# Gate and up weights as whole rows by halves of the contraction, small loads from ScalarE's queue

## The chip, the cores and the metric

The kernel runs on one Trainium2 chip, on all 8 of its cores, each with its own two of the 16 batches and with all the weights. The metric is the device time of the slowest core, in microseconds (us).

## The reference

One layer of cross attention and one of a feed-forward network, both with a residual, in float32. Each batch has 128 rows of 256:

```python
x = x + xattn(layernorm(x), ctx, ctx, Wc, bc)      # 16 heads of 16 in 4 groups, ctx (128, 64)
x = x + ffn(layernorm(x), w_router, w_gate, w_up, w_down, amplitudes, expert_scale, shared_*)

# xattn: softmax(q k^T / 4) v for each head, k = v = ctx of the head's group, then @ Wc.T + bc
# ffn:
probs = softmax(xt @ w_router)                     # 128 experts
topk_p, topk_idx = top_k(probs, 4)
basis = silu((xt @ w_gate).reshape(T, 8, 128)) * (xt @ w_up).reshape(T, 8, 128)
p = amplitudes[..., 0] ** 2 + amplitudes[..., 1] ** 2
mix = p / (p.sum(-1) + EPS)                        # (128, 8)
out = sum over the 4 chosen experts of topk_w * expert_scale * (mix @ basis) @ w_down
out = out + (silu(xt @ shared_w_gate) * (xt @ shared_w_up)) @ shared_w_down
```

`w_gate` and `w_up` are (256, 1024): 256 is the contraction, 1024 are 8 bases of 128. `Wc` is (256, 256).

## The kernel before

Each core takes two batches, n = 0 and 1, of 128 rows, one row to a partition. The order of the work on each engine is written out by hand, and semaphores tie the engines together; an instruction that waits holds up everything behind it on its engine.

**Loads.** SyncE issues all of them, in this order (lines 300 to 315): `rows` of batch 0, `ctx_sb`, `wc_sb`, `rows` of batch 1, `bias_bc` (one row of the bias, read for each of the 128 partitions), four pieces of the weights, the router, the shared gate and up, `amp`, `escale`, and the down weights. `w_all` holds 2560 columns for each of the two halves of the contraction (`KC` = 2, 128 rows each). Its pieces 0 to 3 are gate's first 512 columns, up's first 512, gate's second, up's second, each for both halves of the contraction: 128 partitions by 2 rows by 512 values, so 256 runs of 2 KB. Piece 4 is the shared weights.

**Attention.** TensorE begins with 18 matmuls on constants (`keep_warm`, line 657), and its queue goes on with `mean_projection` (line 664), which waits for `wc_sb`; then come the transposes of keys and queries, the scores for the maxima (line 706), whose maxima VectorE takes (`maxima`, line 1055), and the scores proper (line 735). VectorE prepares the queries in parts (`q_hi`, `q_lo`, lines 1016 and 1022), and GpSimd copies some of them (`q_again`, line 358).

**The weights** are each split into two float32r parts, `w_hi` (a rounded copy) and `w_lo` (what is left). ScalarE makes `w_hi` of piece 0 (line 540) after `evacuate_qT(0, 1)` and ahead of `evacuate_wcT` and `evacuate_q_max_first`. GpSimd makes, after its last `q_again`, in one row: `w_lo` of piece 0, `w_hi` and `w_lo` of piece 1, `w_hi` and `w_lo` of piece 2 (lines 363 and 368), and later `w_lo` of piece 3, whose `w_hi` is ScalarE's. VectorE has the `w_lo` of piece 4. Each works on 1024 values in a partition.

**Small loads.** VectorE squares `amp` (line 1193, `square_amplitudes`) after `maxima(1, 2)` and ahead of `reciprocal(0, 0)` and `maxima(1, 3)`; it waits there for `amp` and `escale`. `bias_statistics` (line 1218) waits for `bias_bc` ahead of `maxima(1, 0)`.

**The wide matmuls.** `wide` (line 819) multiplies three pairs of parts into one bank for one half c of the contraction. `gate`, `up` and `up_quarter` are called for (n, half of the columns, c), and wait at c = 0 for the `w_lo` of their piece, the only one that they read. TensorE's order has them from `up(0, 0, 0)` on, mixed with the end of the attention and the routing: `up(0, 0, 0)`, `gate(0, 0, 0)`, `gate(0, 1, 0)`, and then `gate(0, 0, 1)` as the first with c = 1.

Of the kernel before, what the change touches and what calls it, by code (L numbers as in the profile page):

```python
# [23 lines left out]
F32 = mybir.dt.float32  # L24
# [5 lines left out]
P = 128  # L30
# [14 lines left out]
def build(nc, x, ctx_in, wc, bc, w_router, w_gate, w_up, w_down, amplitudes, expert_scale,  # L45
# [8 lines left out]
    KC = D // P  # L54
# [4 lines left out]
    HALF_K = K // 2  # L59
    W = 512  # L60

    G0, U0, G1, U1, SH = 0, W, 2 * W, 3 * W, 4 * W
    WCOLS = 5 * W
    CONSTS = 4 * B

    with ExitStack() as stack:
        def sb(name, shape, dt=F32):
            return stack.enter_context(nc.sbuf_tensor(name, shape, dt))

        def sem(name):  # L70
            return stack.enter_context(nc.semaphore(name))
# [4 lines left out]
        def sems(name):  # L76
            return [sem(f"{name}{n}") for n in range(B)]
# [12 lines left out]
        bias_bc = sb("bias_bc", [P, D])  # L90
        bias_stats = sb("bias_stats", [P, 6])
        bias_mean = sb("bias_mean", [P, 2])
        wc_sb = sb("wc_sb", [P, KC, D])
# [7 lines left out]
        w_all = sb("w_all", [P, KC, WCOLS])  # L101
        w_hi = sb("w_hi", [P, KC, WCOLS], F32R)
        w_lo = sb("w_lo", [P, KC, WCOLS], F32R)
        amp = sb("amp", [P, K, 2])
# [5 lines left out]
        escale = sb("escale", [P, 1])  # L110
# [4 lines left out]
        ctx_sb = sb("ctx_sb", [P, B, DC])  # L115
# [78 lines left out]
        x_loaded, ctx_loaded, wc_loaded, bias_loaded = sems("x_loaded"), sem("ctx_loaded"), sem("wc_loaded"), sem("bias_loaded")  # L194
        amp_loaded, router_loaded, down_loaded = sem("amp_loaded"), sem("router_loaded"), sem("down_loaded")
        w_loaded = [sem(f"w_loaded{i}") for i in range(5)]
# [8 lines left out]
        w_lo_done = [sem(f"w_lo_done{i}") for i in range(5)]  # L205
# [31 lines left out]
        out_stored = sems("out_stored")  # L237

        block = stack.enter_context(nc.Block())
        PIECES = (G0, U0, G1, U1, SH)  # L240

        def piece(t, i):
            return t[:, :, PIECES[i]:PIECES[i] + W]

        def half_of(t, h):

# [28 lines left out]
        def ffn_bank(n, what, half=0):  # L275
            return ps_ffn[ORDER.index((n, what, half)) % len(ps_ffn)]
# [21 lines left out]
        @block.sync  # L298
        def _(sp):
            sp.dma_start(rows[:, 0, :], x[0]).then_inc(x_loaded[0], 16)  # L300
            sp.dma_start(ctx_sb[:, :, :], ctx_in.rearrange("b t d -> t b d")).then_inc(ctx_loaded, 16)
            sp.dma_start(wc_sb[:, :, :], wc.rearrange("(m p) d -> p m d", p=P)).then_inc(wc_loaded, 16)
            sp.dma_start(rows[:, 1, :], x[1]).then_inc(x_loaded[1], 16)
            sp.dma_start(bias_bc[:, :], bc.partition_broadcast(P)).then_inc(bias_loaded, 16)
            for i, (src, half) in enumerate(((w_gate, 0), (w_up, 0), (w_gate, 1), (w_up, 1))):
                sp.dma_start(piece(w_all, i), src.rearrange("(c p) n -> p c n", p=P)[:, :, half * W:(half + 1) * W]  # L306
                             ).then_inc(w_loaded[i], 16)
            sp.dma_start(router_sb[:, :, :], w_router.rearrange("(c p) n -> p c n", p=P)).then_inc(router_loaded, 16)  # L308
            sp.dma_start(w_all[:, :, SH:SH + SI], shared_gate.rearrange("(c p) n -> p c n", p=P)).then_inc(w_loaded[4], 16)  # L309
            sp.dma_start(w_all[:, :, SH + SI:SH + 2 * SI], shared_up.rearrange("(c p) n -> p c n", p=P)  # L310
                         ).then_inc(w_loaded[4], 16)
            sp.dma_start(amp[:, :, :], amplitudes).then_inc(amp_loaded, 16)  # L312
            sp.dma_start(escale[:, :], expert_scale.rearrange("(e a) -> e a", a=1)).then_inc(amp_loaded, 16)
            sp.dma_start(down_sb[:, 0, :], w_down).then_inc(down_loaded, 16)
            sp.dma_start(down_sb[:, 1:3, :], shared_down.rearrange("(c p) n -> p c n", p=P)).then_inc(down_loaded, 16)
            for n in range(B):
                sp.wait_ge(out_done, n + 1)
                sp.dma_start(out[n], out_sb[n][:, :]).then_inc(out_stored[n], 16)
            for n in range(B):
                sp.wait_ge(out_stored[n], 16)  # L320

        @block.gpsimd
        def _(pool):
# [36 lines left out]

            def weight_hi(i):
                pool.wait_ge(w_loaded[i], 16)
                nc.gpsimd.tensor_tensor(piece(w_hi, i), piece(w_all, i), nc.const_aps.tensor(1.0, [P, KC, W], F32),  # L363
                                        ALU.mult).then_inc(w_hi_done[i], 1)

            def weight_lo(i):
# [78 lines left out]
        def _(act):  # L445
            def round_constants():
                act.wait_ge(ident_made, 1)
                nc.scalar.activation(ident_r[:, :], ident_f[:, :], ACT.Copy).then_inc(const_made, 1)
# [135 lines left out]
            def evacuate_zT(n):  # L584
                act.wait_ge(zT_ps, n + 1)
                nc.scalar.activation(zT[n][:, :], ps_z[n][:, 0:S], ACT.Copy).then_inc(zT_done, 1)

            round_constants()
            k_hi(1)
            k_hi(0)  # L590
# [62 lines left out]
        def _(pe):  # L653
# [162 lines left out]
            def wide(n, what, half, col, c, width=W):  # L816

                for i, (l, r) in enumerate(((yT_hi, w_hi), (yT_hi, w_lo), (yT_lo, w_hi))):
                    t = nc.tensor.matmul(ffn_bank(n, what, half)[:, 0:width], l[n][:, c, :], r[:, c, col:col + width],  # L819
                                         start=(c == 0 and i == 0), stop=(c == KC - 1 and i == 2))  # L820
                return t

            def gate(n, half, c):
                if c == 0:
                    bank_read(pe, n, "gate", half)
                    pe.wait_ge(y_lo_done, n + 1)
                    pe.wait_ge(w_lo_done[2 * half], 1)
                t = wide(n, "gate", half, (G0, G1)[half], c)
                if c == KC - 1:
                    t.then_inc(gate_ps[n], 1)  # L830

            def up(n, half, c):
                if c == 0:
                    bank_read(pe, n, "up", half)
                    pe.wait_ge(y_lo_done, n + 1)
                    pe.wait_ge(w_lo_done[2 * half + 1], 1)
                t = wide(n, "up", half, (U0, U1)[half], c)
                if c == KC - 1:
                    t.then_inc(up_ps[n], HALF_K)

            def up_quarter(n, i, c):

                if c == 0:
                    bank_read(pe, n, "up", 1 + i)
                    pe.wait_ge(y_lo_done, n + 1)
                    pe.wait_ge(w_lo_done[3], 1)
                t = wide(n, "up", 1 + i, U1 + i * (W // 2), c, W // 2)
                if c == KC - 1:
                    t.then_inc(up_ps[n], HALF_K // 2)

            def shared_in(n, c):
                if c == 0:
                    bank_read(pe, n, "shared")
                    pe.wait_ge(y_lo_done, n + 1)
                    pe.wait_ge(w_lo_done[4], 1)
                t = wide(n, "shared", 0, SH, c)
                if c == KC - 1:
                    t.then_inc(shared_ps, 1)
# [509 lines left out]
```

## Time and profile before

| | us |
|---|---|
| median of 3 runs | 58.01 |
| lowest, highest | 57.66, 58.66 |
| span of the profiled execution, slowest core (1) | 55.9 |
| spans of the eight cores | 52.9 to 55.9 |
| the profiled execution's own device time | not listed |

The span runs from a core's first to its last instruction in one profiled execution. On the slowest core TensorE's matmuls are busy for 43.9 us (79%), VectorE 38.2 (68%), ScalarE 28.8 (51%), GpSimd 27.8 (50%). The chain that ended last is, in shares of the span, TensorE 37%, SyncE's queue 19%, VectorE 19% and DMA 14%. In the rows below PE is TensorE, DVE VectorE, ACT ScalarE, POOL GpSimd and SPq SyncE's queue. A row of the timeline has the start, the time that it took, engine and line, operation, output<-inputs with shapes, how many; in brackets how long the engine idled before it and what ended that. A row without brackets had little or no idle time before it. Times are from the core's own start of the span.

### The profile page before, as it was taken

To read this page: it belongs to the slowest core of one execution; us is meant where nothing else is said; L and a number is where in the kernel's file an instruction comes from. 1 tells how busy PE (TensorE), PEld (TensorE's weight loads), DVE (VectorE), ACT (ScalarE), POOL (GpSimd) and SP (SyncE) were. 2 spreads that over 40 slices of the span, in tenths; PEclk is the share of its full clock that TensorE was granted. 3 is DMA by queue.
4 is the path that set the end of the run, shared out by engine and by line. 5 is a ranking of instruction groups with operands and counts; after the bars stand their busy time and mean duration, and the time that the engine had idled before them with its cause. 6 is when DMAs were issued, how large, how long until landed. Compare 5 with 4: busy or idle time off the path is not lost.

```text
span 55.9 us, 961 instructions; the slowest of 8 cores (52.9 to 55.9 us)
## 1 busy us (share of the span) xinstructions
PE 43.9 (79%) x273; PEld 34.7 (62%) x273; DVE 38.2 (68%) x131; ACT 28.8 (51%) x66; POOL 27.8 (50%) x35
## 2 busy tenths in 40 slices
PE   4995995830999980549999999449999999989900
PEld 3762882620894930349848898238887887879600
DVE  3974799984072399996027899899599988565020
ACT  4607673039966773319589962368531540861100
POOL 4034494325999999920000299944000196887000
PEclk9999999999855999995579999999999999999999
DMA  0586889889987300000000000000000000000211
GB/s 0 138 153 173 166 150 182 198 327 394 341 205 233 122 9 0 0 0 0 0 0 6 0 0 0 0 0 0 12 0 0 0 0 0 0 0 0 94 40 53
DMA packets 3876, 4.19 MB, mean 75 GB/s; under 512 B 800, under 2 KB 2848, under 8 KB 3872
## 3 DMA queue, kind: packets, MB, share of 16 engines
q1 hardware_dynamic: 3872, 4.14, 27.5%
q8 instruction: 2, 0.03, 0.2%
q14 instruction: 2, 0.02, 0.1%
HBM read 3.88 MB, written 0.26 MB: 74 GB/s over the span
## 4 chain that ended last, share of the span: by engine, by line
PE 37%; SPq 19%; DVE 19%; DMA 14%; issue 4%; ACT 1%; DVEq 0%; ACTq 0%
PE bank L819 19%; DMA escale<-in_L_ffn_expert_scale 14%; SPq L306 7%; DVE best L1122 4%; SPq L308 4%; DVE amp_sq L1193 3%; DVE xcb L1047 3%; PE bank L785 3%; PE bank L895 3%; PE bank L754 2%; SPq L309 2%; DVE w_lo L1040 2%; PE bank L735 2%; PE bank L900 2%; SPq L312 1%
## 5 line engine op out<-in xcount | busy, mean ns | idle before, releaser
L368 POOL TENSOR_TENSOR w_lo<-w_all,w_hi 128x1024 fp32r<-128x1024 f32 x4 | 10.3, 2566 | 1.9 <-ACT w_hi L540 1.7
L819 PE MATMUL bank<-w_hi,yT_hi 128*128 128x512 f32 (+1 forms) x22 | 9.1, 413 | 0.0
L1055 DVE TENSOR_REDUCE q_parts<-bank 128x4 fp32r<-128x512 f32 x8 | 5.4, 685 | 4.5 <-PE bank L706 4.5
L819 PE MATMUL bank<-w_hi,yT_lo 128*128 128x512 f32 (+1 forms) x22 | 8.2, 374 | 0.0
L819 PE MATMUL bank<-w_lo,yT_hi 128*128 128x512 f32 (+1 forms) x22 | 8.2, 374 | 0.0
L394 POOL TENSOR_TENSOR rstd<-var,neg_half 128x2 f32<-128x2 f32 x2 | 1.5, 754 | 9.1 <-DVE var L1104 9.1
L735 PE MATMUL bank<-q_maxT,kT 128*128 128x256 f32 x16 | 3.9, 366 | 2.2 <-ACT q_maxT L499 2.2
L1168 DVE SCALAR_TENSOR_TENSOR bases<-bank,coeff,gated 128x128 f32<-128x128 f32 x16 | 4.7, 344 | 0.8 <-PE bank L819 0.8
L735 PEld LDWEIGHTS bank<-q_maxT,kT 128*128 128x128 f32 x16 | 2.8, 234 | 3.6 <-ACT q_maxT L499 2.4
L540 ACT ACTIVATE w_hi<-w_all 128x1024 fp32r<-128x1024 f32 x3 | 3.2, 1055 | 3.2 <-DMA w_all<-in_L_ffn_w_gate 3.2
L819 PEld LDWEIGHTS bank<-w_hi,yT_lo 128*128 128x128 f32 x22 | 4.1, 188 | 0.8
L505 ACT ACTIVATE probs<-bank 128x512 f32<-128x512 f32 x7 | 4.1, 603 | 1.0 <-PE bank L735 0.9
L657 PE MATMUL bank<-const-bfloat16-1.0 128*128 128x256 bf16 x18 | 4.0, 415 | 0.8 <-PEq L1355 0.8
L819 PEld LDWEIGHTS bank<-w_hi,yT_hi 128*128 128x128 f32 x22 | 4.2, 192 | 0.5
L819 PEld LDWEIGHTS bank<-w_lo,yT_hi 128*128 128x128 f32 x22 | 4.2, 190 | 0.5
L720 PE MATMUL bank<-ident_r,q_parts 128*128 128x128 f32 x16 | 2.3, 273 | 2.5 <-DVE q_parts L1055 2.5
L706 PE MATMUL bank<-kT,qT 128*128 128x256 f32 x16 | 4.0, 342 | 0.0
L399 POOL TENSOR_TENSOR sum<-bases 128x512 f32<-128x512 f32 x1 | 1.3, 1294 | 5.5 <-DVE bases L1168 5.5
L570 ACT ACTIVATE tanh_g<-bank,rstd 128x512 f32<-128x512 f32 x4 | 2.7, 684 | 2.5 <-PE bank L819 2.4
L363 POOL TENSOR_TENSOR w_hi<-w_all,const-float32-1.0 128x1024 fp32r<-128x1024 f32 x2 | 3.8, 1896 | 0.0
L720 PEld LDWEIGHTS bank<-ident_r,q_parts 128*128 128x128 f32 x16 | 1.8, 154 | 3.0 <-DVE q_parts L1055 3.0
L657 PEld LDWEIGHTS bank<-const-bfloat16-1.0 128*128 128x128 bf16 x18 | 2.5, 142 | 1.8 <-issue 0.7
(140 smaller groups left out, 110.9 us busy)
## 6 DMA issues: line engine op xcount, KB each, us to landing
w_all<-in_L_ffn_w_gate SPq DMA_DIRECT2D x2, 512.0 KB, 10.0
w_all<-in_L_ffn_w_up SPq DMA_DIRECT2D x2, 512.0 KB, 11.3
rows<-in_x SPq DMA_DIRECT2D x2, 128.0 KB, 3.0
wc_sb<-in_L_xattn_Wc SPq DMA_DIRECT2D x1, 256.0 KB, 3.6
w_all<-in_L_ffn_shared_w_gate SPq DMA_DIRECT2D x1, 256.0 KB, 7.0
w_all<-in_L_ffn_shared_w_up SPq DMA_DIRECT2D x1, 256.0 KB, 9.1
down_sb<-in_L_ffn_shared_w_down SPq DMA_DIRECT2D x1, 256.0 KB, 7.0
out<-out_sb SPq DMA_DIRECT2D x2, 128.0 KB, 2.0
```

What stands on the lines that cost most here:

```text
L306: sp.dma_start(piece(w_all, i), src.rearrange("(c p) n -> p c n", p=P)[:, :, half * W:(half + 1) * W]).then_inc(w_loaded[i], 16)
L363: nc.gpsimd.tensor_tensor(piece(w_hi, i), piece(w_all, i), nc.const_aps.tensor(1.0, [P, KC, W], F32), ALU.mult).then_inc(w_hi_done[i], 1)
L368: nc.gpsimd.tensor_tensor(piece(w_lo, i), piece(w_all, i), f32(piece(w_hi, i)), ALU.subtract).then_inc(w_lo_done[i], 1)
L505: nc.scalar.activation(probs[n][v][:, :, :].rearrange("t x s -> t (x s)"), ps_score[v % 2][:, :], ACT.Exp, scale=SCORE_SCALE).then_inc(pro ...
L540: nc.scalar.activation(piece(w_hi, i), piece(w_all, i), ACT.Copy).then_inc(w_hi_done[i], 1)
L657: nc.tensor.matmul(dst[:, 0:W // 2], ones[:, 0:P], ones[:, 0:W // 2], start=True, stop=True)
L706: t = nc.tensor.matmul(ps_max[p][:, 2 * T * j:2 * T * (j + 1)], qT[n][:, h, 2 * p + j, :], kT[:, n, p, :, :].rearrange("r a t -> r (a t)") ...
L720: t = nc.tensor.transpose(ps_qmax[:, (2 * p + j) * S:(2 * p + j + 1) * S].bitcast(F32R), q_block(n, h, p, j), ident_r[:, :])
L735: t = nc.tensor.matmul(ps_score[p][:, 2 * S * a:2 * S * (a + 1)], kT[:, n, p, a, :], q_maxT[n][:, h, 2 * p:2 * p + 2, :].rearrange("r j s ...
L819: t = nc.tensor.matmul(ffn_bank(n, what, half)[:, 0:width], l[n][:, c, :], r[:, c, col:col + width], start=(c == 0 and i == 0), stop=(c == ...
L1055: nc.vector.tensor_reduce(places[:, p, :, :, 3 * DH], ps_max[p][:, :].rearrange("s (j a t) -> s j a t", a=2, t=T), AX.X, ALU.max).then_inc ...
L1168: nc.vector.scalar_tensor_tensor(out=bases[n][:, k, :], in0=src, scalar=coeff[n][:, k:k + 1], in1=gated[half][n][:, i * I:(i + 1) * I], op ...
```

## The change

- `w_all` now has all 1024 gate columns and then all 1024 up columns. A piece is one of the two for one half c of the contraction: piece 0 gate c = 0, 1 up c = 0, 2 gate c = 1, 3 up c = 1. Each is loaded as 128 whole rows of 4 KB. The shared weights stay as they were.
- `gate`, `up` and `up_quarter` wait for the `w_lo` of the piece of their c, at each c and not only at the first.
- SyncE issues `rows` 0, `rows` 1, the four pieces, then the router, the shared weights and the down weights.
- `ctx_sb`, `wc_sb`, `amp`, `escale` and `bias_bc` are issued by ScalarE, in this order, ahead of its first instruction.
- Who makes which part of which piece, and the order of all other work, is as before.

```diff
-    G0, U0, G1, U1, SH = 0, W, 2 * W, 3 * W, 4 * W
+    GATE, UP, SH = 0, 2 * W, 4 * W
...
+        def place_of(what, c):
+            return 2 * c + (what == "up")
         def piece(t, i):
-            return t[:, :, PIECES[i]:PIECES[i] + W]
+            if i == SHARED:
+                return t[:, :, SH:SH + W]
+            c, what = divmod(i, 2)
+            return t[:, c, (GATE, UP)[what]:(GATE, UP)[what] + 2 * W]
...
             sp.dma_start(rows[:, 0, :], x[0]).then_inc(x_loaded[0], 16)
-            sp.dma_start(ctx_sb[:, :, :], ctx_in.rearrange("b t d -> t b d")).then_inc(ctx_loaded, 16)
-            sp.dma_start(wc_sb[:, :, :], wc.rearrange("(m p) d -> p m d", p=P)).then_inc(wc_loaded, 16)
             sp.dma_start(rows[:, 1, :], x[1]).then_inc(x_loaded[1], 16)
-            sp.dma_start(bias_bc[:, :], bc.partition_broadcast(P)).then_inc(bias_loaded, 16)
-            for i, (src, half) in enumerate(((w_gate, 0), (w_up, 0), (w_gate, 1), (w_up, 1))):
-                sp.dma_start(piece(w_all, i), src.rearrange("(c p) n -> p c n", p=P)[:, :, half * W:(half + 1) * W]
-                             ).then_inc(w_loaded[i], 16)
+            for i, (src, c) in enumerate(((w_gate, 0), (w_up, 0), (w_gate, 1), (w_up, 1))):
+                sp.dma_start(piece(w_all, i), src[c * P:(c + 1) * P, :]).then_inc(w_loaded[i], 16)
...
-            sp.dma_start(amp[:, :, :], amplitudes).then_inc(amp_loaded, 16)
-            sp.dma_start(escale[:, :], expert_scale.rearrange("(e a) -> e a", a=1)).then_inc(amp_loaded, 16)
...
+            nc.scalar.dma_start(ctx_sb[:, :, :], ctx_in.rearrange("b t d -> t b d")).then_inc(ctx_loaded, 16)
+            nc.scalar.dma_start(wc_sb[:, :, :], wc.rearrange("(m p) d -> p m d", p=P)).then_inc(wc_loaded, 16)
+            nc.scalar.dma_start(amp[:, :, :], amplitudes).then_inc(amp_loaded, 16)
+            nc.scalar.dma_start(escale[:, :], expert_scale.rearrange("(e a) -> e a", a=1)).then_inc(amp_loaded, 16)
+            nc.scalar.dma_start(bias_bc[:, :], bc.partition_broadcast(P)).then_inc(bias_loaded, 16)
             round_constants()
...
                 if c == 0:
                     bank_read(pe, n, "gate", half)
                     pe.wait_ge(y_lo_done, n + 1)
-                    pe.wait_ge(w_lo_done[2 * half], 1)
-                t = wide(n, "gate", half, (G0, G1)[half], c)
+                pe.wait_ge(w_lo_done[place_of("gate", c)], 1)
+                t = wide(n, "gate", half, GATE + half * W, c)
```

`up` and `up_quarter` are changed as `gate` is.

## Rows read from the trace of the kernel before

**Rows 1.** Span and mean granted TensorE clock of four cores
```profile
core 0: 55.7 us, clock 0.969
core 1: 55.9 us, clock 0.939
...
core 4: 52.9 us, clock 0.968
...
core 7: 55.4 us, clock 0.938
```

**Rows 2.** Timeline (start us, us, what), TensorE: first matmuls on `wc_sb`, cores 0, 2, 3, 4, 5
```profile
6.68 2.04 PE L664 MATMUL bank<-wc_sb,average 128*128 128x256 f32 x4 [1.90 <-issue]
...
6.59 1.10 PE L664 MATMUL bank<-wc_sb,average 128*128 128x256 f32 x4 [1.81 <-issue]
...
5.17 1.81 PE L664 MATMUL bank<-wc_sb,average 128*128 128x256 f32 x4 [0.39 <-issue]
...
5.52 1.10 PE L664 MATMUL bank<-wc_sb,average 128*128 128x256 f32 x4 [1.31 <-issue]
...
6.18 2.05 PE L664 MATMUL bank<-wc_sb,average 128*128 128x256 f32 x4 [1.41 <-issue]
```

**Rows 3.** Timeline, GpSimd: its first `w_lo` on cores 0, 1, 4 and 7
```profile
14.17 2.38 POOL L368 TENSOR_TENSOR w_lo<-w_all,w_hi 128x1024 fp32r<-128x1024 f32 x1
...
13.19 2.37 POOL L368 TENSOR_TENSOR w_lo<-w_all,w_hi 128x1024 fp32r<-128x1024 f32 x1 [1.72 <-ACT w_hi L540]
...
11.61 2.38 POOL L368 TENSOR_TENSOR w_lo<-w_all,w_hi 128x1024 fp32r<-128x1024 f32 x1
...
12.34 2.38 POOL L368 TENSOR_TENSOR w_lo<-w_all,w_hi 128x1024 fp32r<-128x1024 f32 x1
```

**Rows 4.** Timeline of core 1, ScalarE, 0.7 to 13.1 us
```profile
0.73 1.28 ACT L448 ACT_TABLE_LOAD   x1 [0.73 <-PEq L1355]
...
4.56 0.51 ACT L466 ACTIVATE k_parts<-ctx_sb 128x128 fp32r<-128x128 f32 x2 [2.22 <-DMA ctx_sb<-in_ctx]
...
12.06 1.06 ACT L540 ACTIVATE w_hi<-w_all 128x1024 fp32r<-128x1024 f32 x1 [3.18 <-DMA w_all<-in_L_ffn_w_gate]
```

**Rows 5.** Timeline: `amp_sq` and the GpSimd beside it on core 1; `amp_sq` on core 7
```profile
19.82 1.90 POOL L363 TENSOR_TENSOR w_hi<-w_all,const-float32-1.0 128x1024 fp32r<-128x1024 f32 x1
...
19.84 1.91 DVE L1193 TENSOR_TENSOR amp_sq<-amp 128x16 f32<-128x16 f32 x1
...
20.71 0.41 DVE L1193 TENSOR_TENSOR amp_sq<-amp 128x16 f32<-128x16 f32 x1 [2.91 <-DMA escale<-in_L_ffn_expert_scale]
```

**Rows 6.** Timeline of core 4: VectorE at 12.54 us and TensorE at 16.02 us
```profile
12.54 3.38 DVE L1022 SCALAR_TENSOR_TENSOR q_parts<-xc,rstd,q_parts 128x64 fp32r<-128x64 f32 x2
...
16.02 0.51 PE L693 MATMUL bank<-ident_r,q_parts 128*128 128x128 f32 x4 [2.50 <-issue]
```

**Rows 7.** Timeline of core 1: the DMA issues on SyncE, two of 16
```profile
1.65 0.47 SPq L302 DMA_DIRECT2D wc_sb<-in_L_xattn_Wc  x1
...
11.97 0.95 SPq L313 DMA_DIRECT2D escale<-in_L_ffn_expert_scale  x1
```

**Rows 8.** DMA issues of core 1: count, KB each, median us to landing
```profile
w_all<-in_L_ffn_w_gate SPq DMA_DIRECT2D x2, 512.0 KB, 10.0
...
wc_sb<-in_L_xattn_Wc SPq DMA_DIRECT2D x1, 256.0 KB, 3.6
...
escale<-in_L_ffn_expert_scale SPq DMA_DIRECT2D x1, 0.5 KB, 7.8
```

**Rows 9.** Windows of core 1: TensorE clock, DMA share, GB/s at the end
```profile
4.00:6.00 2.00, 1.43 (x7) 0.86 (x6) 0.99 (x4) 1.39 (x5) 1.22 (x5) 1.00 0.72 188
6.00:8.00 2.00, 2.00 (x21) 1.81 (x19) 1.50 (x7) 1.10 (x3) 1.16 (x3) 1.00 0.82 132
...
12.00:14.00 2.00, 0.08 (x1) 0.08 (x1) 1.16 (x4) 1.94 (x4) 0.81 (x1) 1.00 1.05 392
```

**Rows 10.** Timeline of core 1, TensorE: the first wide gate matmul of the second half
```profile
33.75 0.48 PE L819 MATMUL bank<-w_hi,yT_hi 128*128 128x512 f32 x1
```

More of the change, by code:

```diff
@@ L239, in build, with ones_like @@
         block = stack.enter_context(nc.Block())
-        PIECES = (G0, U0, G1, U1, SH)
+        SHARED = 4
+        def place_of(what, c):
+            return 2 * c + (what == "up")
         def piece(t, i):
-            return t[:, :, PIECES[i]:PIECES[i] + W]
+            if i == SHARED:
+                return t[:, :, SH:SH + W]
+            c, what = divmod(i, 2)
+            return t[:, c, (GATE, UP)[what]:(GATE, UP)[what] + 2 * W]
+        def ones_like(i):
+            return nc.const_aps.tensor(1.0, [P, KC, W] if i == SHARED else [P, 2 * W], F32)
         def half_of(t, h):
@@ L362, in weight_hi @@
                 pool.wait_ge(w_loaded[i], 16)
-                nc.gpsimd.tensor_tensor(piece(w_hi, i), piece(w_all, i), nc.const_aps.tensor(1.0, [P, KC, W], F32),
+                nc.gpsimd.tensor_tensor(piece(w_hi, i), piece(w_all, i), ones_like(i),
                                         ALU.mult).then_inc(w_hi_done[i], 1)
@@ L835, in up @@
                     pe.wait_ge(y_lo_done, n + 1)
-                    pe.wait_ge(w_lo_done[2 * half + 1], 1)
-                t = wide(n, "up", half, (U0, U1)[half], c)
+                pe.wait_ge(w_lo_done[place_of("up", c)], 1)
+                t = wide(n, "up", half, UP + half * W, c)
                 if c == KC - 1:
@@ L845, in up_quarter @@
                     pe.wait_ge(y_lo_done, n + 1)
-                    pe.wait_ge(w_lo_done[3], 1)
-                t = wide(n, "up", 1 + i, U1 + i * (W // 2), c, W // 2)
+                pe.wait_ge(w_lo_done[place_of("up", c)], 1)
+                t = wide(n, "up", 1 + i, UP + W + i * (W // 2), c, W // 2)
                 if c == KC - 1:
@@ L854, in shared_in @@
                     pe.wait_ge(y_lo_done, n + 1)
-                    pe.wait_ge(w_lo_done[4], 1)
+                    pe.wait_ge(w_lo_done[SHARED], 1)
                 t = wide(n, "shared", 0, SH, c)
```

## The prediction, made before the change was run

> **What bounds the kernel now.** I read the cores first, since the time is that of the slowest. Spans run from 52.9 to 55.9 us [rows 1] although all eight do the same work, so about 3 us lie in something that differs from core to core. The page's chain of waits names loads (`escale`, 14%) and SyncE's issues ahead of TensorE's long work. So I went to the early timelines and asked where the cores part.
>
> They part before 15 us. The mark I use is the start of GpSimd's first `w_lo`: 14.17 us on core 0, 13.19 on core 1, 12.34 on core 7, 11.61 on core 4 [rows 3]. From there to the end of the span it is 41.5 us on core 0 and 41.3 on core 4 (55.7 - 14.2, 52.9 - 11.6), but 42.7 on core 1 and 43.1 on core 7. So a span is three terms: the start of TensorE's first real work (the mean of the projection, which waits for `wc_sb` at the head of its queue), from there to `w_lo`, and a tail of 41.4 us.
>
> - Core 4: the first matmuls start at 5.52 and `w_lo` comes 6.1 us later. Core 0: they start at 6.68, after 1.90 us of idling, take 2.04 us and not 1.10, and `w_lo` comes 7.5 us later. Core 2 idled almost as long, 1.81 us, and took 1.10; core 3 idled 0.39 and took 1.81 [rows 2]. A wait for `wc_sb` thus costs itself, and on some cores up to 1.4 us on top, as the matmuls after it start at half their pace.
> - Core 1: ScalarE sits 3.18 us, from 8.88 on, in front of `w_hi` until the first half of gate is there at 12.06 [rows 4]. `wcT_c`, `q_maxT` and the exponentials are queued behind it, and GpSimd's `w_lo` waits for it too, 1.72 us [rows 3]. The gate load cost this core 1.7 us.
> - Core 7: VectorE waits 2.91 us for `escale` ahead of `amp_sq` [rows 5], with a maximum behind it for which TensorE waits. Its tail is 1.7 us over the common one.
> - Core 1 again: a 128x16 product took 1.91 us, and ended when a GpSimd instruction of 1.90 us did, begun 0.02 us before it; on core 7 the same one took 0.41 [rows 5]. That is core 1's extra 1.3 us of tail. On core 4 the last part of `q_parts` is held in the same way, 3.38 us for two small instructions, and TensorE idles 2.50 us ahead of its transposes [rows 6]. This hold stands in the common tail: it starts with `w_lo`, whenever that is.
>
> **The change, part by part.**
>
> *Removed by the new order of loads.* Gate's first piece is issued third on SyncE, where `wc_sb` is now, at 1.65 us [rows 7], against 3.14; and neither the projection, the context nor the broadcast of the bias stands ahead of it on its queue. Even at the slowest of the rates in rows 9, 132 GB/s, the 1.1 MB that are then ahead of it, beside it or in it (`x` 256 KB, context 64, projection 256, gate 512), counted from 2 us on, are in by about 10.5 us; at 188 GB/s, by 8. ScalarE reaches `w_hi` at 8.9 us plus whatever TensorE is later. Core 1's 1.7 us go. `amp` and `escale`, the latter issued at 11.97 on core 1 and landed 7.8 us later [rows 7, 8], are issued by 2.6 us and come in far ahead of 19 us: core 7's 2.91 us go. What is late next there is the hold by GpSimd, which the product, moved up to 17.8 (20.71 - 2.91), then meets; so no more is won than the 1.7 us by which its tail exceeds the common one.
>
> *Whole rows.* The bytes are the same, in 128 rows of 4 KB and not 256 of 2 KB. With 2 KB rows the queue has already moved 392 GB/s [rows 9]; I take nothing for the form itself. The splitting instructions keep their 1024 elements a partition: 2.38, 1.90 and 1.06 us stay. The second half of gate's contraction, now the third piece, is ready when GpSimd's row of five is through: on core 1 at 13.19 + 3 x 2.38 + 2 x 1.90 = 24.1 us. It is first used at 33.75 [rows 10], so nothing waits there. The eleven more waits on TensorE's queue are for semaphores long raised: nothing, with the matmuls already issued ahead as cover.
>
> *Added on ScalarE.* Five issues of about 0.47 us [rows 7] are 2.3 us, from 0.73 to 3.1. If the table load (1.28 us) and the rounding of the identity (0.3 us, like one of the two `k_parts`) then follow, `k_parts` starts at about 4.7 and not 4.56 [rows 4]. This 0.15 us is hidden as long as TensorE is waiting for `wc_sb`; were it not, it would be the whole cost. If instead the table load goes first, `wc_sb` is issued at 2.5 and not 1.65: 0.8 us later, which is inside the range below.
>
> *Moved: `wc_sb`.* This is the term that decides. It is issued at 1.2 and not 1.65 us, 0.45 us earlier. But in the old order the weights can't be moved before it, and now gate's first 512 KB, on another queue, are ready from 1.65 us on, when `wc_sb`'s 256 KB have hardly begun. The trace of before has no two load queues, so I bound it. *Lower end:* `wc_sb` keeps its place, and is 0.45 us earlier. *Upper end:* all 512 KB of gate go with or ahead of it at 188 GB/s, the rate of the stretch in which it comes in [rows 9]: 2.8 - 0.45 = +2.3 us; at 160 (the mean of the two slow stretches) +2.8. In that stretch the engines were 0.72 busy, so there is spare room, but not for a threefold load: at full share the rate would be 188 / 0.72 = 261 GB/s, and 512 KB take 2.0 us, or +1.5. At the best rate, 392, it is +0.9. I take +1.3, between these two, as gate's rows and not the small ones then fill the engines.
>
> The Trainium skill speaks to this (DMA: Bandwidth & Descriptors, "Queues, rings and completion order" and "Rules for kernel authors"): each engine takes turns between the queues that have work, a packet at a time, and issuing from several engines buys no bandwidth. By that rule `wc_sb`'s rows of 1 KB would alternate with gate's of 4 KB, and the sum would come out as with my +1.3 or above; no row of before has two such queues to show it.
>
> **The sum.** `wc_sb` released TensorE between 5.2 and 6.7 us; the cores whose first matmuls ran slow, 0, 3 and 5, stood at 6.68, 5.17 and 6.18, 6.0 in the mean [rows 2]. 6.0 + 1.3 = 7.3, less 0.1 as the earlier second `x` clears the way, is 7.2. A core at full pace: 7.2 + 6.1 + 41.4 = 54.7. A core at half pace: 7.2 + 7.5 + 41.4 = 56.1. Of eight cores that all idle 2.4 us there, one at least will be of the second kind. So the slowest core goes from 55.9 to 56.1: two waits removed, one put in their place. The profiled execution's own time isn't listed; its span stands 2.1 us under the median of the runs, 58.01, which I take as what lies around it. Prediction: 58.2 us.
>
> **Rivals.**
>
> 1. *`wc_sb` is not delayed.* Its 0.45 us are won, and no core waits for gate or `escale`. For it: the engines had spare room at 4 to 6 us, and five small loads are little work. Against: 0.72 and 0.82 are not idle engines. The slowest core then starts at 6.2: at half pace 6.2 + 7.5 + 41.4 = 55.1, or 57.2 us; at full pace 53.7, or 55.8; with all cores like core 4, 55.0. Chance 0.33, of which 0.27 is faster by more than 2%.
> 2. *`wc_sb` is late by the whole upper bound, and the kernel is slower.* It comes in after gate's piece and part of up's. Place: the head of TensorE's queue, before any transpose. 6.0 + 2.8 = 8.8; 8.8 + 7.5 + 41.4 = 57.7, or 59.8 us. It decides once the release is past 8.2 us on a core at half pace (8.2 + 7.5 + 41.4 = 57.1). For it: the rate of 132 GB/s in 6 to 8 us. Chance 0.22.
> 3. *The loads move, the end does not.* Gate lands no earlier, as the engines' rate sets it and not the order, and ScalarE still waits until 12: 13.2 + 41.4 to 42.7 gives 54.6 to 55.9, or 56.7 to 58.0. Against: three loads fewer ahead of it. Chance 0.05.
>
> **How the numbers follow.** The forecast, +0.5 to +1.8 us on `wc_sb`, has 0.40 and gives 57.0 to 59.2. A measurement of this kernel tells about 2% from no change, that is 56.85 and 59.17. Faster: 0.27 + 0.02 + 0.01 = 0.30. Slower: 0.22 + 0.03 + 0.02 = 0.27. Within: 0.43. The range takes in the forecast, rival 3, most of rival 2 and rival 1 down to near full pace: 55.6 to 60.0. The forecast's own range is 57.0 to 59.2.
>
> **What would show it.** In the changed kernel's profile: the first matmuls on `wc_sb` start at 7 to 7.5 us on most cores (under 6.2: rival 1; over 8.2: rival 2). ScalarE's `w_hi` has no idle time from a DMA, and `amp_sq` none from `escale`. The cores' spans lie closer together than 3 us, and each is the start of `w_lo` + 41.4. The prediction is wrong if the tail itself changes, say because the hold between GpSimd and VectorE falls on other instructions, or if TensorE's first matmuls are at one pace on all cores.

## The result, and the profile after

The changed kernel takes 59.98 us in the median of 4 runs (59.76 to 60.33), against 58.03 of the kernel before (57.66 to 58.66): a ratio of 1.040, with a 95% interval of 1.030 to 1.050. It is slower by 2.0 us, where 58.2 us and no change that could be told were forecast. The profiled execution took 60.11 us. Ratios, here and below, compare only executions in the faster of the chip's two states, so they are not the quotients of the medians; of `e2_loads_only` no execution was told to be in that state, and its ratio is the least certain.

The cores first, with the clock in the last column:

```profile
core 0: 58.3 us, clock 0.881
core 1: 56.7 us, clock 0.910
core 2: 53.2 us, clock 0.968
...
core 7: 58.2 us, clock 0.881
```

The slowest is at 58.3 us, against 55.9 [rows 1], and the cores have moved apart: 5.1 us between core 0 and core 2, against 3.0. Core 2 is about as fast as the fastest were before (52.9 us [rows 1]). So the question is again where the cores part. From the page, the two load queues, with packets, MB and their share of the engines, and the chain of waits by engine:

```profile
q1 hardware_dynamic: 2384, 3.67, 21.1%
q10 hardware_dynamic: 976, 0.47, 4.2%
...
PE 57%; issue 17%; DVE 14%; DMA 4%; ACT 2%; ACTq 0%; DVEq 0%
```

In the chain SyncE's 19% and the DMA's 14% have given way to 17% of "issue", in which an engine waited for nothing that the profile names. The timeline says where that is. TensorE's first real matmuls on cores 0 and 2, in this order:

```profile
9.68 2.05 PE L674 MATMUL bank<-wc_sb,average 128*128 128x256 f32 x4 [5.46 <-issue]
...
5.88 1.10 PE L674 MATMUL bank<-wc_sb,average 128*128 128x256 f32 x4 [1.51 <-issue]
```

And GpSimd's first `w_lo` on the same cores:

```profile
16.98 2.38 POOL L373 TENSOR_TENSOR w_lo<-w_all,w_hi 128x1024 fp32r<-128x1024 f32 x1
...
11.97 2.38 POOL L373 TENSOR_TENSOR w_lo<-w_all,w_hi 128x1024 fp32r<-128x1024 f32 x1
```

These rows are the counterparts of [rows 2] and [rows 3]. On core 0 TensorE idles 5.46 us ahead of the mean of the projection, which starts at 9.68 and not at 6.68 us; `w_lo` follows 7.3 us later, and the span ends 41.3 us after that (58.3 - 17.0). On core 2 it is 5.88 + 6.1 + 41.2 = 53.2. What is late is the load of `wc_sb`. The loads of core 0, with KB each and the median time from issue to landing:

```profile
w_all<-in_L_ffn_w_gate SPq DMA_DIRECT2D x2, 512.0 KB, 9.2
...
wc_sb<-in_L_xattn_Wc ACTq DMA_DIRECT2D x1, 256.0 KB, 8.4
...
escale<-in_L_ffn_expert_scale ACTq DMA_DIRECT2D x1, 0.5 KB, 10.2
```

`wc_sb` now takes 8.4 us, on core 0 from 1.23 to 9.6. On core 1 before it took 3.6 [rows 8], on core 0 4.9. Over the eight cores it came at 5.0 to 6.6 us before, 5.8 in the mean; now it comes at 5.8 to 9.6, 7.9 in the mean.

It is not the whole load that is late. A load raises its semaphore in sixteen steps (`then_inc(..., 16)`), and the trace keeps the time of each; I read each step as one of sixteen parts of the load being in. On core 0 fourteen parts of `wc_sb` were in by 6.4 us, the other two came at 9.2 and 9.6; on core 6 fourteen were in by 4.5, and the last came at 8.6.

What was to be removed is gone. ScalarE on core 0:

```profile
1.23 0.49 ACTq L594 DMA_DIRECT2D wc_sb<-in_L_xattn_Wc  x1
...
3.24 1.28 ACT L453 ACT_TABLE_LOAD   x1 [3.24 <-issue]
...
4.75 0.49 ACT L471 ACTIVATE k_parts<-ctx_sb 128x128 fp32r<-128x128 f32 x2
...
14.71 1.06 ACT L545 ACTIVATE w_hi<-w_all 128x1024 fp32r<-128x1024 f32 x1
```

`w_hi` starts at 14.71 with no idle time for gate before it, where core 1 had 3.18 us [rows 4]; it starts late because TensorE's work ahead of it is late. VectorE's held pair of small instructions and `amp_sq`, core 0:

```profile
17.91 3.38 DVE L1032 SCALAR_TENSOR_TENSOR q_parts<-xc,rstd,q_parts 128x64 fp32r<-128x64 f32 x2
...
25.35 0.17 DVE L1203 TENSOR_TENSOR amp_sq<-amp 128x16 f32<-128x16 f32 x1
```

`amp_sq` waits for no load, where core 7 waited 2.91 us [rows 5]; the first row is the hold by GpSimd, 3.38 us as in [rows 6]. Last the stretches in which `wc_sb` should have come in; the last three columns are TensorE's clock, the DMA share and GB/s:

```profile
2.00:3.00 1.00, 1.00 (x7) 0.72 (x5) 0.94 (x19) 0.00 (x0) 0.00 (x0) 1.00 0.84 200
3.00:4.00 1.00, 1.00 (x9) 0.70 (x7) 0.61 (x2) 0.76 (x1) 0.00 (x0) 1.00 1.61 235
4.00:5.00 1.00, 0.22 (x2) 0.00 (x0) 0.52 (x3) 0.99 (x4) 0.60 (x1) 1.00 0.90 58
5.00:6.00 1.00, 0.00 (x0) 0.00 (x0) 0.71 (x4) 1.00 (x5) 0.68 (x3) 1.00 0.38 135
6.00:7.00 1.00, 0.00 (x0) 0.00 (x0) 0.79 (x4) 0.12 (x1) 0.35 (x2) 0.94 0.94 286
7.00:8.00 1.00, 0.00 (x0) 0.00 (x0) 0.00 (x0) 0.00 (x0) 0.00 (x0) 0.50 0.85 265
```

TensorE does nothing from 4.2 us on, and at the end of the seventh microsecond the clock granted to it falls to half, 1.2 GHz; its first matmuls after that take 2.05 us where 1.10 is the full pace. The loads dipped to 58 and 135 GB/s in 4 to 6 us, where [rows 9] has 188, though gate, up and the projection had been issued by then. Over the whole wait they were not slow: from 2 us to the landing of `wc_sb` this core moved 215 GB/s, and core 0 of the kernel before 139. What grew is how much went ahead: 1.67 MB had been moved when `wc_sb` was in, and 0.66 MB before. `x`, the context and `wc_sb` are 0.59 MB of it; the other 1.1 MB are mostly weights, about as much as two pieces. SyncE's fourth piece was held up in its issue while this went on:

```profile
3.07 2.06 SPq L314 DMA_DIRECT2D w_all<-in_L_ffn_w_up  x1
```

### The profile page after: what moved, and what is told of

Read it like the earlier page. It is cut to its first block, busy times and chain, and to the rows that moved or that the text cites. A ratio compares the mean times of both kernels' runs of the same rounds, so it can differ in the third digit from the quotient of the medians.

```text
span 58.3 us, 961 instructions; the slowest of 8 cores (53.2 to 58.3 us)
## 1 busy us (share of the span) xinstructions
PE 44.2 (76%) x273; PEld 35.1 (60%) x273; DVE 38.5 (66%) x131; ACT 28.2 (48%) x66; POOL 27.8 (48%) x35
## 4 chain that ended last, share of the span: by engine, by line
PE 57%; issue 17%; DVE 14%; DMA 4%; ACT 2%; ACTq 0%; DVEq 0%
PE bank L829 18%; PE bank L745 5%; PE bank L764 5%; DMA rows<-in_x 4%; PE bank L716 4%; PE bank L703 4%; PE bank L674 4%; DVE best L1132 3%; PE bank L905 3%; DVE w_lo L1050 2%; PE bank L730 2%; PE bank L772 2%; PE bank L691 2%; DVE q_parts L1065 2%; PE bank L795 2%
## 5 line engine op out<-in xcount | busy, mean ns | idle before, releaser
L674 PE MATMUL bank<-wc_sb,average 128*128 128x256 f32 x4 | 2.0, 667 | 5.5 <-issue 5.5
L1045 DVE CAST qT<-bank 128x256 fp32r<-128x256 f32 x2 | 0.8, 407 | 5.9 <-PE bank L703 5.9
L674 PEld LDWEIGHTS bank<-wc_sb,average 128*128 128x128 f32 x4 | 1.2, 324 | 5.9 <-issue 5.7
L1032 DVE SCALAR_TENSOR_TENSOR q_parts<-xc,rstd,q_parts 128x64 fp32r<-128x64 f32 x6 | 4.6, 800 | 0.0
L356 POOL TENSOR_TENSOR wc_c<-wc_sb,wbar 128x256 f32<-128x256 f32 x2 | 1.4, 728 | 5.9 <-ACT wbar L458 5.9
L667 PE MATMUL bank<-const-bfloat16-1.0 128*128 128x256 bf16 x18 | 3.4, 372 | 0.8 <-PEq L1365 0.8
## 6 DMA issues: line engine op xcount, KB each, us to landing
w_all<-in_L_ffn_shared_w_up SPq DMA_DIRECT2D x1, 256.0 KB, 11.2
```

The lines of the kernel that those rows point to most:

```text
L667: nc.tensor.matmul(dst[:, 0:W // 2], ones[:, 0:P], ones[:, 0:W // 2], start=True, stop=True)
L674: t = nc.tensor.matmul(ps_w[:, 0:D], average[:, :], wc_sb[:, m, :], start=(m == 0), stop=(m == KC - 1))
L1032: nc.vector.scalar_tensor_tensor(out=q_place(n, h, 1)[:, :, j], in0=half_of(xc[n], h)[:, :, j], scalar=rstd[n][:, 0:1], in1=f32(q_place(n, ...
```

## The experiments

Below, "`wc_sb` at" is the landing of that load over the eight cores of the profiled execution, and ratios are to the kernel before, run on the same chip, with the 95% interval.

### Rows alone and loads alone: e1_rows_only, e2_loads_only

`e1_rows_only` has the new pieces, and every load on SyncE in the order of before:

```diff
-            nc.scalar.dma_start(ctx_sb / wc_sb / amp / escale / bias_bc ...)   # five issues
+            sp: x 0, ctx_sb, wc_sb, x 1, bias_bc, four pieces as whole rows, router, shared, amp, escale, down
```

> Only the pieces are changed: whole rows of 4 KB by halves of the contraction, every load issued by SyncE in the order of before. Theory (the second queue is the cause: projection rows are delayed by gate rows that another queue makes available): the first matmuls on wc_sb start at 5.2 to 6.7 us as before, the tail is 41.3 us, and the time is within 1% of before, 57.5 to 58.6 us. Rival A (the 4 KB rows are the cause, in any queue): 59 us or more, with the wait for wc_sb or for gate longer than before. Rival B (whole rows load gate faster): ScalarE's wait for gate, 3.18 us on core 1, shrinks, and the time falls by 1 to 2 us.

56.76 us, ratio 0.9957 (0.9886 to 1.0028); `wc_sb` at 5.7 to 6.4 us. The whole rows make no difference, and they are not the cause.

`e2_loads_only` has the old pieces, and the five loads on ScalarE's queue:

```diff
-            sp.dma_start(ctx_sb / wc_sb / amp / escale / bias_bc ...)
+            nc.scalar.dma_start(ctx_sb / wc_sb / amp / escale / bias_bc ...)   # ahead of round_constants()
```

> Only the five small loads are moved to ScalarE's queue; the pieces are the old ones, 256 runs of 2 KB. Theory in its form by packets (the engines take turns, one packet from each queue): each row of wc_sb now waits for 2 KB and not 4 KB, so wc_sb is late by about half as much as in the changed kernel: first matmuls at 6.5 to 8 us on the slow cores, not 9.7, and 58.5 to 59.5 us. In its form by bytes (whatever is queued first on the other side goes first, however it is cut): as the changed kernel, 9.7 us and 60 us. Rival A (4 KB rows): as before, 58 us.

60.24 us, ratio 1.058 (1.021 to 1.094). TensorE's first matmuls, cores 0 and 6:

```profile
6.05 1.10 PE L664 MATMUL bank<-wc_sb,average 128*128 128x256 f32 x4 [1.28 <-issue]
...
9.61 2.05 PE L664 MATMUL bank<-wc_sb,average 128*128 128x256 f32 x4 [4.83 <-issue]
```

The loss is here, all of it as far as the wide interval tells: it comes with the queue, not with the form of the pieces. On six cores `wc_sb` came at 5.9 to 6.6 us, but on two at 9.3 and 9.5. Beside rows of half the length it was late on fewer cores in this one execution, but no less late where it was, so neither form of the theory is met as I put it.

### What stood beside `wc_sb`: e4_weights_held, e8_bias_away

```diff
             sp.dma_start(rows[:, 1, :], x[1]).then_inc(x_loaded[1], 16)
+            sp.wait_ge(wc_loaded, 16)
             for i, (src, c) in enumerate(((w_gate, 0), (w_up, 0), (w_gate, 1), (w_up, 1))):
```

> The changed kernel with one wait on SyncE: the weights are issued only when wc_sb is in. wc_sb stays on ScalarE's queue. Theory: without gate's rows beside it wc_sb is in by 4.8 to 6 us; gate, issued at about 5.2 and not 1.65, lands at 10 to 11 us and ScalarE may wait 1 to 2 us for it; 56 to 58 us. Rival D (ScalarE's queue is slow by itself, or its issues are): wc_sb still comes at 7 to 9.7 us, and the time is 60 us or more.

56.42 us, ratio 0.984 (0.965 to 1.004), not to be told from the kernel before. The load of `wc_sb`, core 0:

```profile
wc_sb<-in_L_xattn_Wc ACTq DMA_DIRECT2D x1, 256.0 KB, 4.1
```

4.1 us in place of 8.4, on the same queue, with the same issues. On all cores it came at 5.3 to 5.9 us, with no part far behind the rest. The weights beside it were the cause, and ScalarE's queue by itself is not slow. The price is where it was expected, on core 1 2.93 us of ScalarE's time in front of gate:

```profile
12.47 1.06 ACT L546 ACTIVATE w_hi<-w_all 128x1024 fp32r<-128x1024 f32 x1 [2.93 <-DMA w_all<-in_L_ffn_w_gate]
```

`e8_bias_away` asks whether the bias, behind `wc_sb` on its queue, has a part:

```diff
-            nc.scalar.dma_start(bias_bc[:, :], bc.partition_broadcast(P)).then_inc(bias_loaded, 16)
+            sp.dma_start(bias_bc[:, :], bc.partition_broadcast(P)).then_inc(bias_loaded, 16)   # behind the four pieces
```

> The changed kernel, but the bias is issued by SyncE behind the four weight pieces; ctx_sb, wc_sb, amp and escale stay on ScalarE's queue. It stood behind wc_sb on that queue. Theory (in the changed kernel gate's rows hold wc_sb back, not the bias behind it): no change from the changed kernel, wc_sb up to 9.5 us on the slowest core, 59.5 to 60.5 us. Rival (the bias disturbs from behind too): wc_sb by 7 us, 58 us or less.

```profile
wc_sb<-in_L_xattn_Wc ACTq DMA_DIRECT2D x1, 256.0 KB, 7.6
...
bias_bc<-in_L_xattn_bc SPq DMA_DIRECT2D x1, 128.0 KB, 13.5
```

59.74 us, where the kernel before had 57.29 beside it, and `wc_sb` at 6.7 to 8.8 us, 7.7 in the mean against 7.9. That is the changed kernel's loss: what stands behind it on its own queue does little.

### What else can stand beside it: e3_wc_back, e5_tiny_on_act, e6_other_rows

`e3_wc_back` was meant as the repair, with context and projection back on SyncE ahead of the weights:

```diff
             sp.dma_start(rows[:, 0, :], x[0]).then_inc(x_loaded[0], 16)
+            sp.dma_start(ctx_sb[:, :, :], ...)      # from ScalarE's queue
+            sp.dma_start(wc_sb[:, :, :], ...)       # from ScalarE's queue
             sp.dma_start(rows[:, 1, :], x[1]).then_inc(x_loaded[1], 16)
```

> The changed kernel with ctx_sb and wc_sb back on SyncE ahead of the second x; amp, escale and bias_bc stay on ScalarE's queue. Theory: wc_sb competes only with rows of the bias and the two tiny loads, first matmuls at 5 to 6.7 us, no wait for escale; slowest core's w_lo at 12 to 14 us, span 53.5 to 55.5, time 55.5 to 57.5 us, faster than before. Rival C (any traffic from ScalarE's queue disturbs the early loads, the bias above all, which now starts at 2 us and reads one row 128 times): first matmuls at 7 us or later, 58.5 us or more.

60.49 us, ratio 1.052 (1.030 to 1.074): my theory missed, and the numbers of its rival C held. Loads of core 1:

```profile
wc_sb<-in_L_xattn_Wc SPq DMA_DIRECT2D x1, 256.0 KB, 7.6
...
bias_bc<-in_L_xattn_bc ACTq DMA_DIRECT2D x1, 128.0 KB, 7.4
```

`wc_sb` came at 8.3 to 9.5 us, with the weights behind it. Now the bias is on the other queue, from the first microseconds, and on core 1 both land about together (1.6 + 7.6 and 1.7 + 7.4); on other cores the bias is up to 1.4 us earlier. Two runs take this apart. `e5_tiny_on_act` puts the bias back too, so that `amp` and `escale` alone stay with ScalarE:

```diff
-            nc.scalar.dma_start(bias_bc[:, :], bc.partition_broadcast(P)).then_inc(bias_loaded, 16)
+            sp.dma_start(bias_bc[:, :], ...)        # behind the second x, as before the change
```

> As e3_wc_back, but the bias too is back on SyncE, in its old place behind the second x; only amp (8 KB) and escale (0.5 KB) stay on ScalarE's queue. In e3_wc_back wc_sb came at 8.3 to 9.5 us, with the bias. Theory 1 (what stood beside wc_sb on the other queue was the bias, and it held it back): wc_sb at 5 to 6.5 us, escale in by 6 us, no waits; 56 to 57.5 us. Theory 2 (any second queue in these first microseconds holds it back): wc_sb still at 7 us or later, 59 us or more.

```profile
wc_sb<-in_L_xattn_Wc SPq DMA_DIRECT2D x1, 256.0 KB, 4.4
...
escale<-in_L_ffn_expert_scale ACTq DMA_DIRECT2D x1, 0.5 KB, 3.7
```

57.29 us, ratio 1.004 (0.999 to 1.010), `wc_sb` at 4.9 to 6.7 us. A second queue does no harm by being there: two loads, 8.5 KB together, pass and cost nothing, and `escale` is in 3.7 us after its issue on core 0, whose loads these are, where it took 7.8 in [rows 8]. The time is that of before, not below it, as gate is still waited for on five cores (3.28 us on one).

`e6_other_rows` keeps `e3_wc_back` but loads the tile of the bias from 128 different rows (another result, and only the load matters here):

```diff
-            nc.scalar.dma_start(bias_bc[:, :], bc.partition_broadcast(P)).then_inc(bias_loaded, 16)
+            nc.scalar.dma_start(bias_bc[:, :], w_down).then_inc(bias_loaded, 16)
```

> As e3_wc_back, but bias_bc is loaded from 128 different rows of 1 KB (those of w_down), which makes another result, in place of one row 128 times; the same number of descriptors and bytes on the same queue. Theory 1a (reading one row from all engines is what is slow, and the rows that alternate with it are as slow): bias_bc lands by 5 us, wc_sb at 5 to 6.5, 56 to 57.5 us. Theory 1b (128 KB on another queue, whatever they are): as e3_wc_back, wc_sb at 8 us or later, about 60 us.

```profile
wc_sb<-in_L_xattn_Wc SPq DMA_DIRECT2D x1, 256.0 KB, 6.5
...
bias_bc<-in_L_ffn_w_down ACTq DMA_DIRECT2D x1, 128.0 KB, 6.2
```

58.46 us, ratio 1.021 (1.016 to 1.026); on core 3, whose loads these are, `wc_sb` took 6.5 us, the longest. Over all cores it came at 6.3 to 8.1 us, the second tile at 6.2 to 7.9. Neither form holds alone. Of the 5.2% by which `e3_wc_back` lost, 2.1 are 128 KB on the other queue whatever they are, and the rest that they are one row of 1 KB, read 128 times; with the interval of `e3_wc_back`, 3.0 to 7.4%, the first share is anything from three to seven tenths.

The parts of `wc_sb` show that the weights and the bias do not hold it back in the same way. Means over the eight cores of each profiled execution, in us: when the middle one of the sixteen parts was in, the twelfth, and the last.

| | beside `wc_sb` on the other queue | middle | twelfth | last |
|---|---|---|---|---|
| kernel before | nothing | 5.1 | 5.5 | 5.8 |
| `e5_tiny_on_act` | 8.5 KB | 5.1 | 5.6 | 5.9 |
| `e4_weights_held` | `x` | 4.7 | 5.2 | 5.7 |
| changed kernel | `x`, weights | 4.9 | 5.3 | 7.9 |
| `e8_bias_away` | `x`, weights | 4.8 | 5.4 | 7.7 |
| `e2_loads_only` | `x`, weights | 4.7 | 5.2 | 7.0 |
| `e11_after_warm`, below | `x`, weights | 5.5 | 7.0 | 8.6 |
| `e6_other_rows` | 128 rows of 1 KB | 5.9 | 6.4 | 7.3 |
| `e3_wc_back` | one row, 128 times | 7.1 | 8.1 | 9.0 |

Beside the weights the middle part is as early as before, and only the last few are late, one or two of them on the worst cores; `e11_after_warm`, with the same loads as the changed kernel, had more late parts. Beside the broadcast row the whole load is late. Which part it is that stays behind, and why, isn't shown.

### A single queue in a better order: e7_one_queue

```diff
+            sp: x 0, ctx_sb, wc_sb, x 1, gate c = 0, up c = 0, amp, escale, bias_bc, gate c = 1, up c = 1, the rest
```

> A candidate for a faster kernel: one queue, SyncE's, with the order x 0, context, wc_sb, x 1, gate c = 0, up c = 0, amp, escale, bias, then the rest; whole rows. Theory: nothing can pass wc_sb, so it lands at 5 to 6.5 us; gate no longer stands behind the bias and lands at 8 to 9.5 us, ahead of ScalarE's need; escale by 15 us. Slowest core at 53 to 55 us span, time 55.5 to 57 us. If it is as e1_rows_only (about 57), then the bias ahead of gate cost nothing.

56.83 us, ratio 1.002 (0.994 to 1.011). No gain. The waits for gate and `escale` are gone, with `escale` in at 11.2 to 13.1 us, but `wc_sb` comes at 5.7 to 7.1 us, and the first matmuls ran at half pace on six cores. Those two terms then set the time, and neither gate nor `escale` does. The theory's premise, that nothing can pass `wc_sb` on one queue, failed on core 7 of the profiled execution, which took 59.90 us: fifteen parts were in by 7.0 us and the last at 9.7, when 1.49 MB had been moved, 1.0 MB of it issued behind `wc_sb` on the same queue.

### The half pace: e10_before_warm, e11_after_warm, e9_held_warm

All three change one number, the count of constant matmuls at TensorE's start:

```diff
-            keep_warm(18, bank[3])
+            keep_warm(24, bank[3])      # e10, on the kernel before; 40 in e11, on the changed one; 22 in e9, on e4
```

> The changed kernel with 40 constant matmuls, TensorE busy until 9.7 us. It splits the loss in two: the wait for wc_sb and the half pace after it. Theory: the first real matmuls start at 9.7 us on every core, at full pace, w_lo at 15.8 and not 17.0; time 58.6 to 59.2 us, 1 to 1.2 below the changed kernel. Rival (pace is not a matter of idling): 60 to 60.5 us.

```profile
0.78 6.13 PE L667 MATMUL bank<-const-bfloat16-1.0 128*128 128x256 bf16 x40 [0.78 <-PEq L1365]
9.22 1.10 PE L674 MATMUL bank<-wc_sb,average 128*128 128x256 f32 x4 [2.32 <-issue]
```

58.99 us, against 59.98 without (ratios to the kernel before 1.026, 1.009 to 1.042, and 1.040). The 40 matmuls were over at 6.9 and not 9.7 us, as the 22 more take 2.7 us where the first 18 take 3.4, and on core 0 TensorE idled 2.32 us (3.16 on core 7); still the first real ones took 1.03 to 1.10 us on every core. `w_lo` followed 6.0 to 6.5 us after they began, against 7.0 to 7.5 on the six slow cores of the changed kernel. So the half pace is up to 1.4 us of a core's span, and the rest of the loss is the wait itself. That it is about 1 us of the kernel's time, as the medians have it, is not shown, as the intervals of the two ratios overlap. Nor does the granted clock explain all of it: on core 4 of the changed kernel and core 0 of the kernel before the four took 2.04 us at a clock of 1.00 in the profile.

> The kernel before with 24 and not 18 constant matmuls ahead of the first real ones, so that TensorE is busy until about 6.1 us and not 4.8. Theory: the half pace of the first real matmuls (1.4 us up to w_lo) comes from the idling ahead of them; with it gone, w_lo follows 6.1 us after the first matmuls on every core whose gate is in. No core starts before 6.1, so 5.2 becomes 6.1 on the early ones; the slowest core has w_lo at 12.8 to 13.2, time 56.5 to 57.5 us. Rival: the half pace comes whatever TensorE did before, and then the time is as before or up to 0.5 us longer.

57.14 us, against 57.32 of the kernel before beside it: not to be told apart. The pace is full on all cores, as expected, but another wait takes the time. Core 0's first matmuls, and ScalarE's `w_hi` on core 6, now the slowest:

```profile
6.50 1.10 PE L664 MATMUL bank<-wc_sb,average 128*128 128x256 f32 x4 [0.56 <-issue]
...
12.32 1.06 ACT L540 ACTIVATE w_hi<-w_all 128x1024 fp32r<-128x1024 f32 x1 [2.81 <-DMA w_all<-in_L_ffn_w_gate]
```

> e4_weights_held with 22 constant matmuls, TensorE busy until 5.7 us, when wc_sb is in on most cores. Theory: no half pace, w_lo at 11.9 to 12.3 except where gate is late; 55.5 to 56.2 us. Rival: as e4_weights_held, 56.4 us.

56.18 us, ratio 0.977 (0.962 to 0.993), against 56.42 for `e4_weights_held`: as expected in direction, in size not to be told from nothing. Gate, issued late, holds core 5 for 2.77 us.

### A version that beats both: e12_wc_first

If the queues share, then `wc_sb` should stand alone on the second one at the time when the first has only short rows in it:

```diff
             sp.dma_start(rows[:, 0, :], x[0]).then_inc(x_loaded[0], 16)
+            sp.dma_start(ctx_sb[:, :, :], ...)
             sp.dma_start(rows[:, 1, :], x[1]).then_inc(x_loaded[1], 16)
...
+            bias_bc on SyncE between the second and the third piece
...
-            nc.scalar: ctx_sb, wc_sb, amp, escale, bias_bc
+            nc.scalar: wc_sb, amp, escale
```

> A candidate: wc_sb, amp and escale, in this order, on ScalarE's queue; on SyncE's x 0, context, x 1, gate and up c = 0, bias, gate and up c = 1, the rest; whole rows. Theory (the queues take turns packet by packet): wc_sb's 16 rows to an engine alternate with 8 of x 0 and 16 of the context, which are as short, and are done before gate's begin: first matmuls at 4.8 to 5.5 us on all cores, w_lo at 11 to 12, time 54.8 to 56 us. Rival (a second queue with 256 KB is slow whatever is beside it): wc_sb at 6.5 us or later, 58 us or more.

55.74 us, ratio 0.958 (0.941 to 0.975): 4.2% below the kernel before, and by the two ratios some 8% below the changed one. First matmuls on cores 1 and 2, then three of the spans:

```profile
4.17 1.07 PE L675 MATMUL bank<-wc_sb,average 128*128 128x256 f32 x4
...
4.48 1.03 PE L675 MATMUL bank<-wc_sb,average 128*128 128x256 f32 x4
```

```profile
core 0: 53.1 us, clock 0.936
core 1: 54.7 us, clock 0.906
core 2: 52.1 us, clock 0.934
```

`wc_sb` came at 4.0 to 5.2 us on all cores, its middle part at 4.0 and its last at 4.5 in the mean, and TensorE did not idle for it on seven. What is late next, on core 1, is gate again:

```profile
11.04 1.06 ACT L548 ACTIVATE w_hi<-w_all 128x1024 fp32r<-128x1024 f32 x1 [2.95 <-DMA w_all<-in_L_ffn_w_gate]
```

## Why the prediction was wrong

The way in which the kernel lost was foreseen, as the second rival (0.22), and not that it would be the last one or two of sixteen parts that are late. The forecast and its sign were wrong. Point by point:

- *A span is the start of TensorE's first work, the way from there to `w_lo`, and a tail of 41.4 us.* Right. In the changed kernel the tails are 41.2 to 41.5 us on all eight cores, and 9.68 + 7.3 + 41.3 gives core 0's 58.3.
- *The waits for gate and for `escale` go.* Right; neither is left on any core, and cores 1 and 7 have the common tail (what core 1's longer one was made of is taken up at the end).
- *Whole rows are worth nothing.* Right: 0.9957 (0.9886 to 1.0028).
- *The issues on ScalarE cost 0.15 us, hidden.* Right: `k_parts` starts at 4.75 us, forecast at 4.7.
- *`wc_sb` is late by 1.3 us.* This step failed. By the mean over the cores it was late by 2.1 us, near the upper end of 2.3; on the slowest core by 3.0 (6.6 to 9.6). I had moved away from the upper end by dividing the rate by the engines' share, 188 / 0.72 = 261 GB/s. The engines did fill up, but to 215 GB/s at a share of 0.93 on core 0. The larger error is the amount: even the upper end put only gate's 512 KB ahead of `wc_sb`, and on core 0 it was about 1.1 MB. The term also took the load as one block that is moved back as a whole, where its middle part was not late at all (4.9 us against 5.1) and its last parts were late by up to 3 us.
- *The slowest core.* Missed as well, in the same sum. I took the mean start of the cores with slow first matmuls, 6.0 + 1.2, for the core that decides. The latest of eight decides, and the spread of the landings grew from 1.5 (5.05 to 6.55) to 3.8 us. Rival 1 was worked out from the latest start (6.68 - 0.45 = 6.2), the forecast was not; with it, and with its own +1.3 - 0.1, the forecast would have been 7.9 + 7.5 + 41.4 = 56.8, or 58.9 us. With the upper end of +2.8 it is 9.5 + 7.5 + 41.4 = 58.4 of span, where 58.3 was measured.
- *The half pace, up to 1.4 us on some core.* Right, on six cores of eight now, with 7.0 to 7.5 us from there to `w_lo`.
- *What would show it.* The first matmuls were to start at 7 to 7.5 us on most cores: only core 4 did (7.07), four were past the 8.2 that I had named for rival 2, and two were under 6.2. The spans were to lie closer together than 3 us: they lie 5.1 apart.

The Trainium skill's rule (DMA: Bandwidth & Descriptors, "Queues, rings and completion order") that the engines take turns between queues agrees in direction with `e4_weights_held`, `e3_wc_back` and `e12_wc_first`, where `wc_sb` was late when weights or the bias stood beside it on the other queue and early without them. In this profile a packet seems to be one row: ScalarE's queue had 896 rows in five loads, and with sixteen more for each load that makes its 976 packets. That turns change with each packet, so that twice the length costs twice the delay, was not borne out by `e2_loads_only` on its two slow cores, nor by the middle part, which was not delayed by rows of either length.

**Open.** Why one or two parts of `wc_sb` stay behind, on some cores and not on others with the same program, no run here settles. It is not tied to two queues alone, as core 7 of `e7_one_queue` shows. Nor does it follow the held issue on SyncE: on core 5 no piece stayed in its issue for over 0.6 us and `wc_sb` came at 8.8, and on core 1 of `e2_loads_only` one stayed for 3.5 us and `wc_sb` came at 6.4. Why the engines moved so little between 4 and 6 us on core 0 is open too.

## What to carry to other kernels

Moving a load to a second queue takes it out of the order that mostly protected it: whatever is issued on the other queue at that time is now beside it, so ask of the load on which the first engine waits what its neighbours will be, and give it neighbours that are short and few. Two loads of 8.5 KB together on the second queue were free; the weight pieces, or one row read for 128 partitions, beside 256 KB were worth 4 to 5% of the kernel. A load is in when its last part is in, so a rate and a number of bytes, worked out for the load as a whole, say little of its end. And where the slowest of several cores is the metric, forecast the latest landing, not the mean one.

## What the runs showed of the hardware

- One row of 1 KB broadcast to 128 partitions by a load slows what shares the engines with it: beside it `wc_sb` came at 8.3 to 9.5 us, beside 128 different rows of the same size at 6.3 to 8.1, and with neither at 4.9 to 6.7.
- A load can be late by its last parts alone: beside the weights fourteen of `wc_sb`'s sixteen parts were in by 4.5 us on core 6, and the last at 8.6.
- A wait that keeps GpSimd back can shorten the tail, but does not always. On core 4 of `e10_before_warm` gate was late, so VectorE's small pair ran before `w_lo` and was not held. Its rows, and then those of core 6 of the same run, where gate was late too:

```profile
12.51 0.47 DVE L1022 SCALAR_TENSOR_TENSOR q_parts<-xc,rstd,q_parts 128x64 fp32r<-128x64 f32 x2
...
13.35 2.36 POOL L368 TENSOR_TENSOR w_lo<-w_all,w_hi 128x1024 fp32r<-128x1024 f32 x1 [1.72 <-ACT w_hi L540]
...
19.41 0.65 DVE L1193 TENSOR_TENSOR amp_sq<-amp 128x16 f32<-128x16 f32 x1
...
core 4: 52.2 us, clock 0.960
```

```profile
12.98 0.47 DVE L1022 SCALAR_TENSOR_TENSOR q_parts<-xc,rstd,q_parts 128x64 fp32r<-128x64 f32 x2
...
13.45 2.36 POOL L368 TENSOR_TENSOR w_lo<-w_all,w_hi 128x1024 fp32r<-128x1024 f32 x1 [1.36 <-ACT w_hi L540]
...
20.44 1.55 DVE L1193 TENSOR_TENSOR amp_sq<-amp 128x16 f32<-128x16 f32 x1
...
core 6: 54.7 us, clock 0.938
```

The pair took 0.47 us on both, and not 3.38. On core 4 the tail was 38.9 us (52.2 - 13.35) and not 41.3; on core 6 it was 41.3 all the same. What differs is `amp_sq`, held for 1.55 us on core 6 and hardly on core 4. So it is over all runs: of six cores on which the pair was free, three have short `amp_sq` (0.45 to 0.65 us) and a tail of 38.8 to 38.9 (the others are core 1 of `e4_weights_held` and core 6 of `e9_held_warm`), and three have it held for 1.4 to 1.9 us and a tail of 41.3 or more. The third of those is core 1 of the kernel before, whose pair was free (12.36 us, 0.47) and whose tail was 42.7; the prediction had read it as the common tail plus the hold of `amp_sq`. The Trainium skill (SBUF — State Buffer, "SBUF: two separate sides") has GpSimd and such VectorE instructions share one pair of ports, which the first to start keeps for its whole instruction. These rows agree; in these runs the 2.4 us were won only where both holds were gone. An order in which VectorE's small instructions are always first was not tried.
